# Token stage in 8 chunks of 128 partitions, the last two expert tiles joined by products, overflow rounds behind one branch

## The chip, the cores and the metric

One core of a Trainium2 chip runs the whole kernel. The metric is device microseconds of that core for one execution. Lower is better.

## What is computed

One block of a vision tower on 16 images of 96x96x3: patches of 16x16 with four shifted copies become 576 tokens of width 192, then a Mamba layer and a mixture of 32 experts are added. Cut to what matters here:

```python
x5 = concatenate([x] + shifts(x), -1)            # 5 copies: none, right, left, down, up
tokens = patchify(x5, 16)                        # (16, 36, 3840)
mu, var = mean(tokens), mean((tokens - mu) ** 2)
h = ((tokens - mu) * rsqrt(var + 1e-3) * gamma + beta) @ W + b        # (16, 36, 192)
h = h + mamba(layernorm(h))
# experts: top 2 of 4 groups, top 2 of 8 experts in each, weights comb (576, 32)
xf = layernorm(h).reshape(-1, 192)
a = gelu(einsum('nd,edm->nem', xf, W1) + b1)     # m = 768
y = einsum('nem,emd->ned', a, W2) + b2
h = h + einsum('ne,ned->nd', comb, y)
```

## The kernel before

The tokens stand in 6 tiles of 96 (NT = 6, TP = 96). Five engines run programs of their own, written in order by hand; semaphores join them. SyncE (SP) issues nearly all loads and stores on one queue.

**Token stage.** A patch with its one-pixel border is a window of 18x18x3 = 972 values. Shifted copies read the same window, so the five shifts of W, scaled by gamma, are summed into one effective weight `weff` of 972x192. The host lays the window out as NKC = 9 chunks of KC = 108 partitions. SP loads W (`wsh_s`, five shifts) and the image (`x_s`) in four groups of chunks, LOADS = (0,1), (1,3), (3,6), (6,9): weights of a group, then its image part, then the next group; after them the constants `cst`, parameters `par` and the weights of the Mamba layer, on the same queue. Per chunk DVE makes `weff` in five instructions (L1304, L1307); ACT makes five products with beta (`bprod`, L948) and a scaled square of the image (L956); POOL sums the beta products of a group in five instructions (`bsum`, L1155); DVE sums the squares (L1293). TensorE makes per group a row sum of `weff` and, per chunk, six token products (`token_mm`), accumulated over the chunks; then products for the sums of squares (x6) and for the bias. A matmul of float32 stands as two records in the trace. DVE and POOL then make the normalised tokens `h1`, a layernorm and TensorE's transposes.

**Expert stage.** Tokens are gathered per expert into TILES = 28 tiles of CAP = 128 slots: 8 of fixed experts, 8 full and 8 mixed ones (two experts share the slots) in turn, and 4 mixed ones at the end. For each tile POOL gathers token rows from HBM by an indirect DMA (L1229), TensorE transposes them, computes hidden rows and, after the gelus on ACT, `output(s)`; DVE scales the result into `y_s` (`output_copy`, L1645); POOL adds its rows by indirect DMAs (L1233) into three sums in HBM in turn (`out`, `acc`, `acc2`; semaphores `added[0..2]`). A full tile takes one add, a mixed tile two; an add waits for the one three before it. The slot numbers `idx` and weights `wgt` of four tiles come from `group_slots(g)` on DVE; the last group's (tiles 24 to 27) run in step 20.

**Overflow.** Experts with more tokens than their slots fill up to 19 further tiles. Each engine reads their number and runs `Fori` over two rounds, each behind an `If`, with ten turns written out in a round.

**End.** SP waits for all adds, loads the three sums back in three pieces of two token tiles (nine loads, L503), DVE adds them in two instructions a piece (L1792, L1794), SP stores each piece (L507).

Of the kernel before, what the change touches and what calls it, by code (L numbers as in the profile page):

```python
# [7 lines left out]
ALU = mybir.AluOpType  # L8
# [7 lines left out]
BATCH, IMG, CH, PATCH = 16, 96, 3, 16  # L16
# [6 lines left out]
KC, NKC = 2 * WIN * CH, WIN // 2  # L23
# [28 lines left out]
OVER = 10  # L52
OVER_ROUNDS = -(-MAX_OVER // OVER)
OVER_PAD = OVER * OVER_ROUNDS
# [9 lines left out]
NSUM = 3  # L64
MIXED = sum(len(p) > 1 for p in PARTS)
# [32 lines left out]
CC_N = CC_RANK + RANKED  # L98
# [16 lines left out]
def build_program(nc, x_t, w_sh, gb, consts, params, rows, w_in, w_dt, w_rt, wx, b2, out, acc, acc2, xn, bc, dbg=None):  # L115
# [5 lines left out]
    with ExitStack() as ctx:  # L121
# [121 lines left out]
        calc2 = region([GROUP])  # L243
        pre = region([2, NMC // 2 * CAP])
# [88 lines left out]
        added = [sem(f"added{k}") for k in range(NSUM)]  # L333
        acc_zero, total_ready, stored = sem("acc_zero"), sem("total_ready"), sem("stored")
        ld_total = [sem(f"ld_total{b}") for b in range(NT // 2)]

        x_added, x_turns = sem("x_added"), sem("x_turns")
# [32 lines left out]
        def adds(k):  # L370

            return (adds_to(TILES - 1) + NSUM - 1 - k) // NSUM

# [31 lines left out]
        def turn(i, q, past):  # L405

            return i * OVER + (past + q + 1)

# [10 lines left out]
        PAIRED = STEPS - 3  # L419

# [4 lines left out]
        def _(sp):  # L425
# [54 lines left out]
            def over_weights(i, q, r, done):  # L480

                e = sp.value_load(eidi[0:1, bass.ds(i * OVER + q, 1)], min_val=0, max_val=NE - 1)
                sp.dma_start(slot(r), wx[bass.ds(e, 1)].rearrange("a p c -> p (a c)")).then_inc(done, 16)

            n_over = over_count(sp)
            with sp.Fori(0, OVER_ROUNDS) as i:
                with sp.If(n_over > i * OVER):
                    sp.wait_ge(w2_done, TILES)
                    for q in range(OVER):
                        over_weights(i, q, 0, ld_ring[0])  # L490
                        sp.wait_ge(w2_done, turn(i, q, TILES))
                        sp.sem_inc(x_turns, 1)
                        sp.wait_ge(x_added, i * (16 * OVER) + 16 * (q + 1))
                        sp.sem_inc(x_turns, 1)
# [19 lines left out]
        def _(pe):  # L514
# [379 lines left out]
            for s in range(TILES):  # L894
# [18 lines left out]
            with pe.Fori(0, OVER_ROUNDS) as i:  # L913
                with pe.If(n_over > i * OVER):
                    pe.wait_ge(wgt_ready, GROUPS)
                    pe.wait_ge(idx_ready, GROUP + GROUPS - 1)
                    pe.wait_ge(y_ready, TILES)
                    for q in range(OVER):
                        pe.wait_ge(pfacts_ready, turn(i, q, RANKED))
                        pe.wait_ge(oh_ready, turn(i, q, TILES))  # L920
                        facts_rows(lambda t: pfacts[:, t, 0:GROUP], 0, 0, 1).then_inc(facts_mm, 1)
                        pe.wait_ge(fs_ready, turn(i, q, GROUPS))
                        mm(PS[:, 7, 0:NSEL], fs[:, 0:CAP], sel[:, 0]).then_inc(slot_mm, 1)
                        pe.wait_ge(ld_xg[0], i * (16 * OVER) + 16 * (tile_gathers(0) + q + 1))
# [12 lines left out]
        def _(act):  # L937
# [143 lines left out]
            def over_expert(i, q):  # L1081

                return act.value_load(eidi[0:1, bass.ds(i * OVER + q, 1)], min_val=0, max_val=NE - 1)
# [42 lines left out]
            with act.Fori(0, OVER_ROUNDS) as i:  # L1126
                with act.If(n_over > i * OVER):
                    act.wait_ge(w2_done, TILES)
                    act.wait_ge(slot_mm, GROUPS)
                    for q in range(OVER):  # L1130
                        e = over_expert(i, q)
                        act.wait_ge(facts_mm, turn(i, q, GROUPS))
                        act.copy(fs[:, 0:CAP], PS[:, 7, 0:CAP]).then_inc(fs_ready, 1)
                        act.wait_ge(h_mm, i * (2 * OVER) + 2 * (TILES + q + 1))
                        for m in range(NMC):
                            gelu(0, 0, m, over_bias(e, m), gelu_done)
# [760 lines left out]
```

## Time and profile before

| | us |
|---|---|
| median of 3 runs | 390.85 (388.95 to 392.83) |
| profiled execution | 391.11, span 389.3 |
| TensorE matmul busy | 329.3 (85%) |
| VectorE busy | 256.4 (66%) |
| ScalarE busy | 181.6 (47%) |
| GpSimd busy | 208.3 (54%) |

The profile is of one execution; its span runs from the first to the last instruction, its time includes what lies around it. PE is TensorE's matmuls, PEld its weight loads, DVE VectorE, ACT ScalarE, POOL GpSimd, SP SyncE and SPq its DMA issues. `L1307` is a line of the kernel. A row of the timeline says when the first of a run of like instructions starts and how long the run takes. `[4.62 <-DVE work L1307]` is idle time of the engine before it, and what ended it. PEclk is TensorE's granted clock: 1.00 is 2.4 GHz, 0.50 is 1.2 GHz.

### The profile page before, as it was taken

To read this page: it belongs to the slowest core of one execution; us is meant where nothing else is said; L and a number is where in the kernel's file an instruction comes from. 1 tells how busy PE (TensorE), PEld (TensorE's weight loads), DVE (VectorE), ACT (ScalarE), POOL (GpSimd) and SP (SyncE) were. 2 spreads that over 40 slices of the span, in tenths; PEclk is the share of its full clock that TensorE was granted. 3 is DMA by queue.
4 is the path that set the end of the run, shared out by engine and by line. 5 is a ranking of instruction groups with operands and counts; after the bars stand their busy time and mean duration, and the time that the engine had idled before them with its cause. 6 is when DMAs were issued, how large, how long until landed. Compare 5 with 4: busy or idle time off the path is not lost.

```text
span 389.3 us, 7544 instructions
## 1 busy us (share of the span) xinstructions
PE 329.3 (85%) x2637; PEld 261.8 (67%) x2637; DVE 256.4 (66%) x493; ACT 181.6 (47%) x439; POOL 208.3 (54%) x151
## 2 busy tenths in 40 slices
PE   2779399988999999999852899999999999999910
PEld 1669254777788898898741669887677777755500
DVE  2597745699899899999759876667545552232203
ACT  4694025889758676775000143331444444425400
POOL 3694340529977666768310407276647475754540
PEclk9969669899999999999975589999999999999965
DMA  6984000301343334334995127989769799898236
GB/s 216 274 318 131 0 1 2 125 0 62 122 175 128 127 138 147 139 125 170 395 408 223 30 57 267 279 267 282 191 208 294 240 284 285 278 283 263 23 37 174
DMA packets 21103, 69.77 MB, mean 179 GB/s; under 512 B 2997, under 2 KB 12194, under 8 KB 16746
## 3 DMA queue, kind: packets, MB, share of 16 engines
q1 hardware_dynamic: 15490, 63.71, 45.7%
q0 software_dynamic: 5568, 5.51, 8.7%
q8 instruction: 23, 0.38, 0.4%
q14 instruction: 22, 0.18, 0.1%
HBM read 63.81 MB, written 5.39 MB: 178 GB/s over the span
## 4 chain that ended last, share of the span: by engine, by line
PE 65%; DVE 10%; POOL 9%; DMA 6%; issue 5%; ACT 2%; SPq 1%; ACTq 0%; POOLq 0%; DVEq 0%
PE PS L516 60%; POOL ring L1191 4%; DMA work<-in_w_sh 4%; POOL work L359 3%; PE PS L855 2%; PE PS L801 2%; ACT work L1114 1%; DMA out<-work,idx 1%; DMA un<-acc 1%; PE PS L561 1%; SPq L503 1%; DVE PS L1307 1%; DVE st L1350 1%; PE PS L802 1%; DVE work L1545 1%
## 5 line engine op out<-in xcount | busy, mean ns | idle before, releaser
L516 PE MATMUL PS<-ring,work 72*128 72x144 f32 (+8 forms) x928 | 99.7, 336 | 0.4 <-ACT work L1048 0.4
L516 PEld LDWEIGHTS PS<-ring,work 72*128 72x128 f32 (+4 forms) x928 | 83.8, 157 | 13.6 <-issue 7.8
L516 PE MATMUL PS<-work 128*32 128x192 f32 (+10 forms) x808 | 87.8, 357 | 1.9 <-ACT work L1048 1.4
L516 PEld LDWEIGHTS PS<-work 128*32 128x32 f32 (+6 forms) x808 | 68.4, 152 | 15.5 <-issue 10.6
L359 POOL TENSOR_TENSOR work<-work 128x1152 f32<-128x1152 f32 x23 | 61.5, 2675 | 22.4 <-DVE work L1446 19.2
L1440 DVE TENSOR_TENSOR_SCAN PS<-work,PS 128x1152 f32<-128x1152 f32 x24 | 61.4, 2560 | 5.0 <-PE PS L516 3.9
L1229 POOL DMA_INDIRECT work<-xn,idx x28 | 29.5, 1053 | 57.8 <-issue 20.5
L1114 ACT ACTIVATE work<-PS,par 128x96 f32<-128x96 f32 (+2 forms) x144 | 30.7, 345 | 59.8 <-PE PS L855 59.8
L516 PE MATMUL PS<-work,cst 128*128 128x288 f32 x206 | 56.9, 420 | 1.2 <-POOL work L359 1.0
L516 PEld LDWEIGHTS PS<-work,cst 128*128 128x128 f32 x206 | 38.4, 195 | 11.9 <-POOL work L359 1.6
L1233 POOL DMA_INDIRECT acc<-work,idx x26 | 38.6, 1483 | 11.3 <-issue 8.0
L1029 ACT ACTIVATE work<-work 128x560 f32<-128x560 f32 x48 | 33.9, 754 | 21.2 <-DVE PS L1440 21.2
L1079 ACT ACTIVATE work<-PS,par 128x128 f32<-128x128 f32 x96 | 26.8, 395 | 33.8 <-PE PS L516 33.8
L1041 ACT ACTIVATE work<-work 128x576 f32<-128x576 f32 x48 | 39.0, 860 | 2.9 <-DVE work L1433 2.9
L1446 DVE SCALAR_TENSOR_TENSOR work<-work,PS 128x1152 f32<-128x1152 f32 x24 | 32.5, 1354 | 0.8
L1636 DVE COPY work<-PS 128x256 f32<-128x256 f32 x28 | 11.8, 420 | 30.3 <-PE PS L802 30.2
L1233 POOL DMA_INDIRECT out<-work,idx x14 | 21.5, 1534 | 18.1 <-DVE work L1645 10.9
L1191 POOL TENSOR_TENSOR ring<-cst,work 72x1152 f32<-72x1152 f32 x8 | 17.1, 2150 | 20.8 <-DVE work L1395 15.3
L1545 DVE TENSOR_TENSOR work<-work,cst 96x768 bf16<-96x768 f32 (+3 forms) x40 | 27.6, 710 | 0.3 <-issue 0.2
L1155 POOL TENSOR_TENSOR work<-work 108x576 f32<-108x576 f32 (+2 forms) x20 | 22.0, 1101 | 10.3 <-ACT work L948 7.8
L1654 DVE COPY work<-PS 128x384 f32<-128x384 f32 x24 | 12.3, 552 | 22.2 <-PE PS L516 22.2
L1645 DVE TENSOR_SCALAR work<-PS,wgt 128x192 f32<-128x192 f32 x28 | 11.6, 414 | 16.6 <-PE PS L516 16.4
(183 smaller groups left out, 375.1 us busy)
## 6 DMA issues: line engine op xcount, KB each, us to landing
ring<-in_wx SPq DMA_DIRECT2D x16, 1152.0 KB, 6.3
work<-in_wx SPq DMA_DIRECT2D x16, 1152.0 KB, 8.3
work<-bc SPq DMA_DIRECT2D x24, 576.0 KB, 3.7
work<-in_w_sh SPq DMA_DIRECT2D x2, 1215.0 KB
work<-in_x_t SPq DMA_DIRECT2D x2, 729.0 KB
acc<-zero_s SPq DMA_DIRECT2D x2, 432.0 KB, 8.8
work<-in_w_sh SPq DMA_DIRECT2D x1, 810.0 KB
win_s<-in_w_in SPq DMA_DIRECT2D x1, 768.0 KB
```

The source lines that it names most:

```text
L359: engine.tensor_tensor(p_s[:, k].rearrange("p t n i -> p (t n i)"), w_s[:, k], cc_n[:, k], ALU.mult).then_inc(done, 1)
L516: return pe.matmul(o, a, b, start=start, stop=stop, **k)
L1029: last = act.activation(a_s[:, k, :, n].rearrange("p t (b l) -> p t b l", l=L)[:, :, :, 1:L], d_view[:, j, :, :, 1:L], ACT.Exp, scale=av[: ...
L1041: last = act.activation(th_s[:, k, :, n], s_view[:, j].rearrange("p (t i) -> p t i", t=TGN), ACT.Tanh, scale=av[:, 2, q:q + 1], bias=guard[:])
L1079: act.activation(hT[:, k, m], PS[:, 2 * b + m % 2, (m // 2) * CAP:(m // 2 + 1) * CAP], ACT.Gelu, bias=bias).then_inc(done, 1)
L1114: act.activation(hT[:, k, m, lo:hi], PS[:, 2 * k + b, m // 2 * CAP + lo:m // 2 * CAP + hi], ACT.Gelu, bias=bias_of(m)).then_inc(gelu_done, 1)
L1191: pool.tensor_tensor(b_diag(g).rearrange("p (t n i) -> p t n i", n=NG, i=TGS), ident[0:TGS, 0:TGS].unsqueeze(1).unsqueeze(1).to_broadcast( ...
L1229: pool.indirect_dma_start(tile, None, xn[:], bass.IndirectOffsetOnAxis(ap=idx[:, col:col + 1], axis=0)).then_inc(done, 16)
L1233: pool.indirect_dma_start(sums_v[k][:], bass.IndirectOffsetOnAxis(ap=at_rows, axis=0), src, None, compute_op=ALU.add).then_inc(done, 16)
L1440: dve.tensor_tensor_scan(t1_cols(s), a_s[:, k].rearrange("p t n i -> p (t n i)"), t1_cols(s), 0.0, ALU.mult, ALU.add).then_inc(scan_done, 1)
L1446: dve.scalar_tensor_tensor(out=w_s[:, k], in0=th_s[:, k].rearrange("p t n i -> p (t n i)"), scalar=1.0, in1=t1_cols(s), op0=ALU.add, op1=A ...
L1545: return dve.tensor_tensor(o, pos.to_broadcast([TP, NT, n]), iota.unsqueeze(1).to_broadcast([TP, NT, n]), ALU.is_equal)
```

## The change

Three things change.

The window is padded to 1024 rows on the host and cut into 8 chunks of 128 partitions; the last load group is (6,8).

Tiles 26 and 27 are no longer added in HBM. DVE makes for each a map `ohT` (slot to token: 128 slots by 576 token numbers, 1.0 where equal) when their slot numbers are known. TensorE multiplies it with `y_s` into PSUM for the six token tiles. DVE adds the result to the loaded sums in three further instructions behind all others, and the stores wait for these.

The overflow rounds become one `If` around a loop of 19 turns with one turn written out; the turns use another buffer of `xgT` and `hT`.

```diff
-KC, NKC = 2 * WIN * CH, WIN // 2
+KC, NKC = 128, 8
 LOADS = ((0, 1), (1, 3), (3, 6), (6, NKC))
+LAST = 2
+ADDED = TILES - LAST
...
             n_over = over_count(sp)
-            with sp.Fori(0, OVER_ROUNDS) as i:
-                with sp.If(n_over > i * OVER):
...
+            with sp.If(n_over > 0):
+                sp.wait_ge(w2_done, TILES)
+                with sp.Fori(0, MAX_OVER) as i:
...
             for b in range(NT // 2):
                 two = slice(2 * b, 2 * b + 2)
-                sp.wait_ge(total_ready, 2 * (b + 1))
+                sp.wait_ge(final_ready, b + 1)
                 sp.dma_start(out_v[:, two], h1[:, two]).then_inc(stored, 16)
...
+            def combine(s, tiles, first, last):
+
+                for t in tiles:
+                    ins = mm(PS[0:TP, SUM_BANK[t // 2], (t % 2) * D:(t % 2 + 1) * D], ohT[:, s - ADDED, t * TP:(t + 1) * TP], y_s[:, s % RING],
+                             first and t % 2 == 0, last, skip_group_check=True)
+                    if last and t % 2 == 1:
+                        ins.then_inc(last_mm, 1)
+
+            pe.wait_ge(ohT_ready, LAST)
+            pe.wait_ge(y_ready, TILES - 1)
+            combine(TILES - 2, range(0, 4), True, False)
             output(TILES - 1)
+            pe.wait_ge(y_ready, TILES)
+            combine(TILES - 1, range(0, 4), False, True)
+            combine(TILES - 2, range(4, NT), True, False)
+            combine(TILES - 1, range(4, NT), False, True)
...
-                if s >= 1:
+                if 1 <= s <= ADDED:
                     output_add(s - 1)
-            output_add(TILES - 1)
...
+                for s in range(max(ADDED, g * GROUP), (g + 1) * GROUP):
+                    j, k = s % GROUP, s - ADDED
+                    dve.tensor_tensor(last_idx[:, k:k + 1], f[:, j:j + 1, 0], calc[:, j:j + 1], ALU.add).then_inc(last_ready, 1)
+                    dve.wait_ge(last_ready, k + 1)
+                    dve.tensor_scalar(ohT[:, k], cst[:, CC_TOKEN:CC_TOKEN + N], last_idx[:, k:k + 1], None, ALU.is_equal).then_inc(ohT_ready, 1)
...
+            for b in range(NT // 2):
+                two = slice(2 * b, 2 * b + 2)
+                dve.wait_ge(total_ready, 2 * b + 2)
+                dve.wait_ge(last_mm, b + 1)
+                dve.tensor_tensor(h1[:, two], PS[0:TP, SUM_BANK[b], 0:2 * D].rearrange("p (t d) -> p t d", t=2), h1[:, two],
+                                  ALU.add).then_inc(final_ready, 1)
...
-    p = p.transpose(2, 4, 5, 0, 1, 3).reshape(NKC, KC, N).transpose(1, 0, 2)
+    p = np.pad(p.transpose(2, 4, 5, 0, 1, 3).reshape(WINDOW, N), ((0, NKC * KC - WINDOW), (0, 0)))
+    p = p.reshape(NKC, KC, N).transpose(1, 0, 2)
```

On DVE, the third and the last group of the token stage stand so before; `work` is SBUF, `gbs` holds gamma, `PS` is PSUM:

```order
L1304 TENSOR_SCALAR PS<-work,gbs 108x192 x3
L1307 SCALAR_TENSOR_TENSOR PS<-work,gbs,PS 108x192 x9
L1307 SCALAR_TENSOR_TENSOR work<-work,gbs,PS 108x192 x3
L1293 TENSOR_TENSOR PS<-work,PS 108x2x288 x2
L1304 TENSOR_SCALAR PS<-work,gbs 108x192 x3
L1307 SCALAR_TENSOR_TENSOR PS<-work,gbs,PS 108x192 x9
L1307 SCALAR_TENSOR_TENSOR work<-work,gbs,PS 108x192 x3
L1293 TENSOR_TENSOR PS<-work,PS 108x2x288 x5
```

and so in the changed kernel:

```order
L1325 TENSOR_SCALAR PS<-work,gbs 128x192 x3
L1328 SCALAR_TENSOR_TENSOR PS<-work,gbs,PS 128x192 x9
L1328 SCALAR_TENSOR_TENSOR work<-work,gbs,PS 128x192 x3
L1314 TENSOR_TENSOR PS<-work,PS 128x2x288 x2
L1325 TENSOR_SCALAR PS<-work,gbs 128x192 x2
L1328 SCALAR_TENSOR_TENSOR PS<-work,gbs,PS 128x192 x6
L1328 SCALAR_TENSOR_TENSOR work<-work,gbs,PS 128x192 x2
L1314 TENSOR_TENSOR PS<-work,PS 128x2x288 x4
```

The order stays; the last group loses one chunk's instructions. On TensorE the changed kernel ends its last two tiles so (L862 are the transposes of a mixed tile's hidden rows, the rows with 96x192 the new joining products, those with 64x192 `output`):

```order
L523 MATMUL PS<-work 64x384 x8
L523 MATMUL PS<-work 64x192 x12
L862 MATMUL PS<-cst,work 128x128 x6
L523 MATMUL PS<-work 96x192 x4
L523 MATMUL PS<-work 64x192 x12
L523 MATMUL PS<-work 96x192 x8
```

Four joining products stand ahead of the output of tile 27, eight behind it. On POOL the kernel before ends its adds so, with the overflow count read behind them:

```order
L1233 DMA acc<-work,idx 704x192 x2
L1233 DMA out<-work,idx 704x192
L1233 DMA acc<-work,idx 704x192 x2
L1233 DMA out<-work,idx 704x192
L1233 DMA acc<-work,idx 704x192 x2
L1233 DMA out<-work,idx 704x192
L415 TENSOR_LOAD eidi
```

and in the changed kernel so:

```order
L1254 DMA acc<-work,idx 704x192 x2
L1254 DMA out<-work,idx 704x192
L1254 DMA acc<-work,idx 704x192 x2
L422 TENSOR_LOAD eidi
```

The last row of adds holds both adds of tile 25; the four adds of tiles 26 and 27, which stood behind them, are gone.

## Rows read from the trace of the kernel before

**Rows 1.** Page, chain that ended last: share of the span by engine

```profile
PE 65%; DVE 10%; POOL 9%; DMA 6%; issue 5%; ACT 2%; SPq 1%; ACTq 0%; POOLq 0%; DVEq 0%
```

**Rows 2.** Chain of waits, 0 to 40 us: start us, us, what

```profile
3.31 14.07 DMA work<-in_w_sh
...
22.30 16.97 PE PS L516 x84
```

**Rows 3.** Timeline of PE, token stage: start us, us, then the instructions

```profile
13.59 4.08 PE L516 MATMUL PS<-work 108*96 108x193 f32 x24
...
32.22 1.14 PE L516 MATMUL PS<-work,ones 108*96 108x192 f32 x6
33.20 6.05 PE L516 MATMUL PS<-work 108*96 108x193 f32 x36
```

**Rows 4.** Timeline, DVE's first instructions on groups 1 and 2

```profile
9.27 0.74 DVE L1304 TENSOR_SCALAR PS<-work,gbs 108x192 f32<-108x192 f32 x2 [1.70 <-DMA work<-in_w_sh]
...
17.41 1.06 DVE L1304 TENSOR_SCALAR PS<-work,gbs 108x192 f32<-108x192 f32 x3 [4.28 <-DMA work<-in_w_sh]
```

**Rows 5.** Windows: stretch, length, busy of engines, PEclk, DMA share, GB/s

```profile
8.00:10.00 2.00, 2.00 (x7) 1.77 (x7) 0.73 (x2) 1.86 (x6) 1.71 (x3) 1.00 1.07 268
...
18.00:20.00 2.00, 0.00 (x0) 0.00 (x0) 1.93 (x7) 2.00 (x7) 1.37 (x1) 1.00 0.80 318
20.00:22.00 2.00, 0.00 (x0) 0.00 (x0) 1.93 (x7) 2.00 (x7) 1.71 (x3) 0.89 0.81 335
22.00:24.00 2.00, 1.70 (x5) 1.53 (x6) 1.90 (x5) 2.00 (x6) 1.86 (x2) 0.50 0.76 298
```

**Rows 6.** Page, DMA issues: count, KB each, median us to landing

```profile
ring<-in_wx SPq DMA_DIRECT2D x16, 1152.0 KB, 6.3
...
work<-in_w_sh SPq DMA_DIRECT2D x2, 1215.0 KB
work<-in_x_t SPq DMA_DIRECT2D x2, 729.0 KB
```

**Rows 7.** Windows, the first 10 us and while expert weights load

```profile
0.00:10.00 10.00, 2.29 (x7) 2.09 (x8) 3.04 (x9) 4.50 (x11) 3.41 (x11) 1.00 0.69 218
...
194.00:196.00 2.00, 0.36 (x3) 0.03 (x1) 1.93 (x10) 0.00 (x0) 0.62 (x1) 1.00 1.04 438
```

**Rows 8.** Chain of waits, 340 to 390 us

```profile
373.81 4.14 DMA out<-work,idx
...
378.04 0.34 SPq L503
...
385.70 0.56 DVE h L1792
...
386.29 0.55 DVE h L1794
```

**Rows 9.** Timeline of POOL, sums of the beta products

```profile
7.27 9.23 POOL L1155 TENSOR_TENSOR work<-work 108x192 f32<-108x192 f32 x10 [5.64 <-ACT work L948]
18.63 15.37 POOL L1155 TENSOR_TENSOR work<-work 108x576 f32<-108x576 f32 x10 [2.12 <-ACT work L948]
```

**Rows 10.** Timeline, second add of tile 25 and output copy of tile 27

```profile
365.91 1.42 POOL L1233 DMA_INDIRECT acc<-work,idx  x1 [0.31 <-issue]
...
370.86 0.42 DVE L1645 TENSOR_SCALAR work<-PS,wgt 128x192 f32<-128x192 f32 x1 [3.38 <-PE PS L516]
```

**Rows 11.** Line L1233 in 340 to 390 us, issue to landing

```profile
DMA to landing us min/median/max: 3.1/4.0/6.0
```

**Rows 12.** Page, groups of instructions: POOL's gathers over the whole span

```profile
L1229 POOL DMA_INDIRECT work<-xn,idx x28 | 29.5, 1053 | 57.8 <-issue 20.5
```

**Rows 13.** Groups by form: count, busy us, mean ns, idle before

```profile
L1155 POOL TENSOR_TENSOR work<-work 108x384 f32<-108x384 f32 x5 | 5.0, 999 | 0.7
...
L1406 DVE TENSOR_SCALAR work<-work 128x576 f32<-128x576 f32 x2 | 0.9, 450 | 0.0
...
L1725 DVE TENSOR_TENSOR h<-PS,h 96x1152 f32<-96x1152 f32 x1 | 1.3, 1344 | 0.0
```

**Rows 14.** Timeline, the output copy that follows the last group's slots

```profile
331.38 0.42 DVE L1645 TENSOR_SCALAR work<-PS,wgt 128x192 f32<-128x192 f32 x1 [1.40 <-PE PS L516]
```

More of the change, by code:

```diff
@@ L97 @@
 CC_RANK = CC_NUM + RANKED
-CC_N = CC_RANK + RANKED
+CC_TOKEN = CC_RANK + RANKED
+CC_N = CC_TOKEN + N
 GC_G, GC_B, GC_CNT = 0, NKC * NSH, 2 * NKC * NSH
@@ L403, in slots_step, with turn @@
             return (1, 1, GROUP + 1)[g] if g <= 2 else (g - 1) * GROUP
-        def turn(i, q, past):
-            return i * OVER + (past + q + 1)
+        def turn(i, past, each=1):
+            return i * each + (past + 1) * each
         def tile_gathers(r):
@@ L419, in build_program @@
         PAIRED = STEPS - 3
+        SUM_BANK = (0, 1, 5)
         block = ctx.enter_context(nc.Block())
@@ new lines, in _ @@
+            with pe.If(n_over > 0):
+                pe.wait_ge(wgt_ready, GROUPS)
+                pe.wait_ge(idx_ready, GROUP + GROUPS - 1)
+                with pe.Fori(0, MAX_OVER) as i:
+                    pe.wait_ge(pfacts_ready, turn(i, RANKED))
+                    pe.wait_ge(oh_ready, turn(i, TILES))
+                    facts_rows(lambda t: pfacts[:, t, 0:GROUP], 0, 0, 1).then_inc(facts_mm, 1)
+                    pe.wait_ge(fs_ready, turn(i, GROUPS))
+                    mm(PS[:, 7, 0:NSEL], fs[:, 0:CAP], sel[:, 0]).then_inc(slot_mm, 1)
+                    pe.wait_ge(ld_xg[0], turn(i, tile_gathers(0), 16))
+                    token_transposes(PS[:, 6], xg[:, 0]).then_inc(xgT_mm, 1)
+                    pe.wait_ge(xgT_ready, turn(i, TILES))
+                    pe.wait_ge(ld_ring[0], turn(i, NE // NSLOT, 16))
+                    hidden_of(0, 1, h_mm)
+                    pe.wait_ge(gelu_done, i * NMC + (gelus(TILES) + NMC))
+                    for m in range(NMC):
+                        last = mm(PS[:, 4, 0:D], hT[:, 1, m], w2_rows(0, m), m == 0, m == NMC - 1)
+                    last.then_inc(w2_done, 1)
+                    pe.wait_ge(y_ready, turn(i, TILES))
+                    pe.sem_inc(x_turns_pe, 1)
@@ L1125, in _ @@
             n_over = over_count(act)
[L1126 to L1136, printed above, removed]
-                        act.wait_ge(w2_done, turn(i, q, TILES))
-                        act.sem_inc(x_turns, 1)
+            with act.If(n_over > 0):
+                act.wait_ge(w2_done, TILES)
+                act.wait_ge(slot_mm, GROUPS)
+                with act.Fori(0, MAX_OVER) as i:
+                    e = over_expert(i)
+                    act.wait_ge(facts_mm, turn(i, GROUPS))
+                    act.copy(fs[:, 0:CAP], PS[:, 7, 0:CAP]).then_inc(fs_ready, 1)
+                    act.wait_ge(h_mm, turn(i, TILES, 2))
+                    for m in range(NMC):
+                        gelu(1, 1, m, over_bias(e, m), gelu_done)
+                    act.wait_ge(w2_done, turn(i, TILES))
+                    act.sem_inc(x_turns_act, 1)
         @block.gpsimd
@@ L1259, in _ @@
                     token_rows(s + AHEAD)
-                if s >= 1:
+                if 1 <= s <= ADDED:
                     output_add(s - 1)
-            output_add(TILES - 1)
             pool.wait_ge(eid_ready, 1)
             n_over = over_count(pool)
-            with pool.Fori(0, OVER_ROUNDS) as i:
-                with pool.If(n_over > i * OVER):
-                    for k in range(NSUM):
-                        pool.wait_ge(added[k], 16 * adds(k))
-                    for q in range(OVER):
-                        pool.wait_ge(idx_ready, turn(i, q, GROUP + GROUPS - 1))
-                        gather(xg[:, 0], TILES, ld_xg[0])
-                        pool.wait_ge(y_ready, turn(i, q, TILES))
-                        add(y_s[:, 0], idx[:, TILES:TILES + 1], 0, x_added)
-                        pool.wait_ge(x_added, i * (16 * OVER) + 16 * (q + 1))
+            with pool.If(n_over > 0):
+                for k in range(NSUM):
+                    pool.wait_ge(added[k], 16 * adds(k))
+                with pool.Fori(0, MAX_OVER) as i:
+                    pool.wait_ge(idx_ready, turn(i, GROUP + GROUPS - 1))
+                    gather(xg[:, 0], TILES, ld_xg[0])
+                    pool.wait_ge(y_ready, turn(i, TILES))
+                    add(y_s[:, 0], idx[:, TILES:TILES + 1], 0, x_added)
+                    pool.wait_ge(x_added, turn(i, 0, 16))
+                    pool.sem_inc(x_turns_pool, 1)
         @block.vector
```

109 lines of the change are left out of this document (45 added, 64 removed).

## The prediction, made before the changed kernel ran

> **What bounds the kernel now.** I read the chain of waits first, since the changed parts lie in the first tenth of the program and in its last 25 us. Over the whole span it is 65% TensorE [rows 1]. Two stretches are not plain TensorE work. At the start the third weight load ends the wait of 14.07 us; DVE then builds three chunks of effective weights, and from 22.30 one chain of 84 matmul records runs [rows 2]. At the end nothing computes: POOL's last indirect add is issued at 373.81, lands 4.14 us later, SP issues nine loads of the three partial sums from 378.04, and the last pair of sums on DVE starts at 385.70 [rows 8].
>
> TensorE's own rows for the token stage [rows 3] show where the time goes. Group 1 (two chunks) ends at 13.59 + 4.08 = 17.67, then TensorE is idle for 4.62 us. Group 2 (three chunks, the row sum and the tokens) takes from 22.30 [rows 2] to 32.22, 9.92 us. Group 3, the same work, takes from 32.22 to 33.20 + 6.05 = 39.25, 7.03 us. The difference of 2.89 us is the clock: 0.89 in 20 to 22 us and 0.50 in 22 to 24 [rows 5], that is, the lower level (1.2 GHz) after the idle stretch. So one chunk costs TensorE 7.03 / 3 = 2.34 us at the full level. DVE waits 4.28 us for the weights of group 2, has them at 17.41 [rows 4], and TensorE starts 22.30 - 17.41 = 4.89 us later.
>
> **Token stage: what moves and what it costs.** The same window of 972 values per patch, cut 9 x 108 before, is cut 8 x 128 with 52 rows of zeros. Shapes in the free dimension stay, so I price an instruction on 128 partitions like one on 108. The last group has two chunks for three. The bytes per chunk grow by 128/108. From the sizes in [rows 6] (405 KB of weights and 243 KB of image per chunk, now 480 and 288), what must arrive before group 2 can start is 6 x 405 + 3 x 243 = 3159 KB before and 6 x 480 + 3 x 288 = 3744 KB after. By bytes alone the load would come later. But the present loads don't fill the DMA engines. Just after group 2's landing, with group 3 and more still queued, the share is 0.80 and 0.81 at 318 and 335 GB/s; in 8 to 10 us it is 1.07 at only 268 GB/s [rows 5]. Between the landing of group 1's weights (9.27, [rows 4]) and of group 2's (17.41) only 486 + 1215 KB = 1.74 MB of this stage's data were due, 214 GB/s, less than what the engines moved. So part of the engines serves later loads (constants, parameters) early, and then idles. A load of 128 rows for the experts shows what all engines do: 438 GB/s at a share of 1.04 [rows 7].
>
> The Trainium skill (DMA: Bandwidth & Descriptors, "Why a DMA increments its semaphore by 16 and not by 1") says that a load is spread over the largest number of engines up to 16 that divides its slowest dimension: 12 for 108 rows and 16 for 128. A share of 12/16 = 0.75 is what it would give where only such loads run, and the trace's 0.80 is near it. By it alone each engine has 8 rows for 9, group 2's weights would come at about 8/9 of their time, 15.5, and the sum would be 1.5 us smaller.
>
> By the rows: up to group 1's weights 3 x 480 + 288 = 1728 KB = 1.77 MB are due; the first 10 us move 218 GB/s on the mean [rows 7], so with nothing overtaking they are there at 8.1, and I take 8.5; at the latest 9.27 grows by 128/108 to 11.0. Then 576 + 1440 KB = 2.06 MB are due: 4.8 us at 438 GB/s, 6.5 at 318 (18 to 20 us, [rows 5]), 9.6 at 214. The landing is thus between 13.3 and 20.6. I take 8.5 + 5.5 = 14.0, near the expert load, as its rows have the same 128 partitions and several KB. Then:
> - TensorE starts group 2 at 14.0 + 4.89 = 18.9, for 22.30: -3.4 us.
> - One chunk less in the last group: -2.34 us.
> - Group 1 now runs from about 12.1 to 16.9, so TensorE idles 2.0 us for 4.62. I take it that the clock then stays up: -2.89 us. If it falls anyway, this term is nothing.
> Together -8.6 us; the token products end at 18.9 + 5 x 2.34 = 30.6 for 39.25. At a landing of 15.4 with the clock down the stage gains 4.3 us (the high side I allow), at 13.3 it gains 9.3.
>
> What runs beside it must not become last. POOL sums the bias products: group 2 and 3 take 15.37 us for ten [rows 9], 1.54 each; the two smaller groups end at 7.27 + 9.23 = 16.5. After: 16.5 + 5 x 1.54 = 24.2, then five of the two-chunk form at about 1.1 (0.999, [rows 13], and the gap) end at 29.7. TensorE wants them at 30.6 + about 1.1 for the 12 small squares products, 31.7. So 2 us of cover, and each further microsecond won ahead of it is lost beyond that. ACT's squares end with ten products for fifteen, before POOL, and are covered too. All that comes later hangs on the embedded tokens and moves with them one for one.
>
> **The end: what goes and what comes.** Before, 40 indirect adds: one for each of 16 full tiles, two for each of 12 mixed. Four go (tiles 26 and 27). The last add kept is the second of tile 25, at 365.91 [rows 10]; four follow it. An add takes 3.1 to 6.0 us from issue to landing, 4.0 in the median [rows 11]. So SP may start its loads at 365.91 + 4.0 = 369.9 for 378.04 (369.0 to 371.9 by the ends): -8.1. The nine loads and their last landing cost 385.70 - 378.04 = 7.66 as before: 377.6. DVE's last pair is 386.29 + 0.55 - 385.70 = 1.14 more.
> Added behind it: three sums from PSUM, 96x384. A 96x1152 one from PSUM takes 1344 ns [rows 13], a third is 448, and 550 is what a 96x384 one takes from SBUF [rows 8]; three are 1.4 to 1.75, I take 1.7, all on the path, since the code runs them after all the pairs. The stores follow closer together, three in 1.2 us where they were 1.9 us apart: 0.2. The way from the last sum to the end of the span is 389.3 - 386.84 = 2.4, as before. End: 377.6 + 1.1 + 1.7 + 0.2 + 2.4 = 383.0 for 389.3: -6.2 us.
>
> What hides the joining products. Each is two records at about 168 ns (36 in 6.05 us, [rows 3]), 12 products 4.0 us. Four stand ahead of output(27), 1.35 us; the copy of that tile ended at 370.86 + 0.42 [rows 10] and so ends by 372.6; the remaining eight, 2.7 us, end by 375.3, over 2 us before the last load lands at 377.6. At the lower clock the twelve take 4 us more and end at 379.3, 0.6 us after DVE could use them: that is the price without the cover. DVE's maps come with the last group of slots: two 128x576 compares at 450 ns (the nearest form from SBUF, [rows 13]) or up to 672 (half of the PSUM row of 1344), and two small adds, 1.4 us (1.2 to 1.9) with gaps. They stand ahead of the copy of tile 19's output, before which DVE idles 1.40 us until 331.38 [rows 14]: at most 0.5 us on that copy, which TensorE needs only for output(21). I put 0.2 in the sum. Without that idle stretch they cost 1.4.
> The constants grow by 128x576 values, 288 KB, about 0.7 us of loading at 438 GB/s, needed only at the transposes 15 us later: nothing. The overflow rounds ran not once: POOL's gathers number 28, one a tile [rows 12]. A skipped branch for two skipped rounds lies in POOL's and DVE's idle time: nothing.
>
> **Sum.** -8.6 - 6.2 + 0.2 = -14.6 us. The profiled execution took 391.11, 0.26 over the median of the three; 391.1 - 14.6 = **376.5**.
>
> **The rivals.**
> - The load comes at 15.4 or a little later (318 GB/s is a limit of memory, not of engines; for it: the windows of this stage stay at or under 335; against it: the expert loads), and the clock falls in the idle stretch. The stage gains 4.3 or less: 381. Chance 0.19. The eight ninths of the Trainium skill's page (DMA: Bandwidth & Descriptors, the same section) give a landing like this, 1.5 us dearer than the forecast if the clock stays up.
> - Bytes decide: 3744 KB for 3159 at the pace at which they were delivered, landing at about 20. TensorE starts at 24.9, ends at 24.9 + 11.7 + 2.9 = 39.5: no gain, and 385.2 in all. Against it is the idle share in [rows 5]. Chance 0.07.
> - The join pays nothing: the last kept add lands late behind other traffic, or the joining products or the three sums on DVE are last by 6 us. The traffic is gone by then, and the products are covered by 2 us. 376.5 + 6.2 = 382.7. Chance 0.07.
> - Slower: an overflow tile is counted. The one branch then runs all 19 turns, where before a round had ten. A turn is a chain of an expert load (6.3 us to landing, [rows 6]), a tile's products and an add (4.0): over 12 us, so over 230 us in all, near 610. It decides from a single overflow tile; [rows 12] shows none for these inputs. With other unforeseen losses, chance 0.03.
> - The forecast: 0.64, its own range 373 to 379.5.
>
> **How the numbers follow.** The likeliest is 376.5. The low end, 372.5, is the early landing (0.7 more), an early last add (0.9), short sums (0.3) and about 2 us by which the runs shown differ from their median. The high end, 383, takes in the first and the third rival; left out are the byte-bound case, the slow one and a rest. This kernel's change of 1% is about what a measurement tells from none, so faster means under 387. The four cases that gain hold 0.97; 0.02 of them I leave to a byte-bound case that loses a little more and ends within 1%, and 0.01 of the last case ends there too: faster 0.95, within 1% 0.03, slower 0.02.
>
> **What would show it.** Right: DVE's third wait for weights ends near 14, the DMA share while it waits is near 1; TensorE's group 2 starts near 18.9 at a granted clock of 1.00; the token products end near 31; 36 adds; SP's loads start 8 us before earlier against the last tile's output than they stood; three sums at the end, each near 0.5. Wrong: group 2's weights at 16 or later, a clock of 0.50 in the token products, TensorE waiting for POOL's sums, or a final wait of DVE for TensorE.

## The result, and the profile of the changed kernel

| | before | after |
|---|---|---|
| median, us | 391.17 (388.95 to 392.83, 4 runs) | 372.61 (372.32 to 373.44, 4 runs) |
| ratio | | 0.9529 [0.9485, 0.9574] |
| span of the profiled execution | 389.3 | 370.7 |
| its mean granted clock | 0.914 | 0.943 |

The forecast was 376.5. The gain is 18.6 us where 14.6 were forecast; 372.61 lies at the very bottom of the range, 0.1 us above its low end. Some executions of a kernel come out more than 1.5% above its fastest one; they are left out of the medians and the ratios below.

The page of the changed kernel: the span, the busy time of TensorE, the granted clock in 40 slices, the chain by engine, the groups of adds, the instruction queues.

```profile
span 370.7 us, 7514 instructions
...
PE 326.5 (88%) x2647; PEld 260.5 (70%) x2647; DVE 256.6 (69%) x494; ACT 179.4 (48%) x433; POOL 201.2 (54%) x147
...
PEclk9998598999999999999965589999999999999999
...
q8 instruction: 21, 0.34, 0.4%
q14 instruction: 16, 0.13, 0.1%
...
PE 59%; DVE 14%; POOL 8%; DMA 7%; issue 7%; ACT 2%; SPq 2%; POOLq 0%; ACTq 0%; DVEq 0%
...
L1254 POOL DMA_INDIRECT acc<-work,idx x24 | 36.1, 1503 | 11.0 <-issue 7.2
...
L1254 POOL DMA_INDIRECT out<-work,idx x12 | 18.6, 1553 | 15.6 <-DVE work L1671 9.0
```

TensorE's share of the chain falls from 65% [rows 1] to 59%. The adds number 24 + 12 = 36.

The timeline of the token stage (start, length, instructions, and what ended the wait), answering to [rows 2 to 4, 9]:

```profile
8.46 0.74 DVE L1325 TENSOR_SCALAR PS<-work,gbs 128x192 f32<-128x192 f32 x2 [0.83 <-DMA work<-in_w_sh]
...
12.78 4.08 PE L523 MATMUL PS<-work 128*96 128x193 f32 x24
13.36 1.06 DVE L1325 TENSOR_SCALAR PS<-work,gbs 128x192 f32<-128x192 f32 x3 [1.03 <-DMA work<-in_w_sh]
...
18.25 1.22 PE L523 MATMUL PS<-work,ones 128*96 128x192 f32 x6 [1.38 <-DVE work L1328]
...
25.84 4.09 PE L523 MATMUL PS<-work 128*96 128x193 f32 x24
...
30.73 1.20 PE L523 MATMUL PS<-work,ones 128*96 128x192 f32 x6
```

The windows of the same stage, as in [rows 5]: length, busy time of the five engines, granted clock, DMA share, GB/s:

```profile
8.00:10.00 2.00, 2.00 (x7) 1.77 (x7) 1.49 (x4) 2.00 (x6) 1.65 (x3) 1.00 1.09 458
...
14.00:16.00 2.00, 2.00 (x14) 1.99 (x13) 1.93 (x7) 2.00 (x8) 1.71 (x3) 1.00 1.02 426
...
18.00:20.00 2.00, 1.75 (x11) 1.59 (x12) 1.90 (x5) 2.00 (x6) 1.71 (x3) 1.00 1.00 408
```

The weights of group 2 are there at 13.36 instead of 17.41, DVE's wait for them is 1.03 us instead of 4.28 [rows 4], and TensorE starts on them at 18.25 instead of 22.30 [rows 2]. It idles 18.25 - (12.78 + 4.08) = 1.39 us instead of 4.62 and stays at 1.00, the upper level (2.4 GHz). The token products end at 25.84 + 4.09 = 29.93 instead of 39.25: 9.3 us earlier. In these windows the DMA engines are full at 408 to 458 GB/s, where [rows 5] had 268 GB/s at a full share or 318 at 0.80.

The chain of waits from 342 us on, answering to [rows 8]:

```profile
342.30 8.93 DMA out<-work,idx
...
355.47 3.02 DMA acc<-work,idx
...
358.67 0.34 SPq L510
...
362.51 3.07 DMA un<-acc
...
365.60 0.57 DVE h L1817
```

And the timeline there: the first map of DVE, the last kept adds, the output copies of tiles 26 (357.22) and 27 (361.45), the joining products and the three sums from PSUM.

```profile
320.20 0.52 DVE L1631 TENSOR_SCALAR work<-cst,work 128x576 f32<-128x576 f32 x1
...
321.49 0.42 DVE L1671 TENSOR_SCALAR work<-PS,wgt 128x192 f32<-128x192 f32 x1 [0.15 <-PE PS L523]
...
352.03 1.41 POOL L1254 DMA_INDIRECT out<-work,idx  x1 [2.84 <-DMA out<-work,idx]
...
355.47 1.42 POOL L1254 DMA_INDIRECT acc<-work,idx  x1 [0.31 <-issue]
...
357.22 0.42 DVE L1671 TENSOR_SCALAR work<-PS,wgt 128x192 f32<-128x192 f32 x1 [1.03 <-PE PS L523]
...
361.45 0.42 DVE L1671 TENSOR_SCALAR work<-PS,wgt 128x192 f32<-128x192 f32 x1 [3.81 <-PE PS L523]
361.92 2.84 PE L523 MATMUL PS<-work 128*96 128x192 f32 x16 [0.52 <-DVE work L1671]
...
366.66 1.48 DVE L1824 TENSOR_TENSOR h<-PS,h 96x384 f32<-96x384 f32 x3
```

SP's loads start 19.4 us earlier (358.67 for 378.04). The last joining product ends at 361.92 + 2.84 = 364.76, ahead of the last pair of sums at 365.60, so the products are covered. The span's 18.6 us divide as follows.

| stretch | before | after | change | forecast |
|---|---|---|---|---|
| start to the end of the token products | 39.25 | 29.93 | -9.3 | -8.6 |
| from there to the issue of tile 25's last add | 326.66 | 325.54 | -1.1 | +0.2 |
| from that issue to the end of the span | 23.39 | 15.23 | -8.2 | -6.2 |

### The profile page after: what moved, and what is told of

It reads as the page before. It is cut to its first block, busy times and chain, and to the rows that moved or that the text cites. A ratio compares the mean times of both kernels' runs of the same rounds, so it can differ in the third digit from the quotient of the medians.

```text
span 370.7 us, 7514 instructions
## 1 busy us (share of the span) xinstructions
PE 326.5 (88%) x2647; PEld 260.5 (70%) x2647; DVE 256.6 (69%) x494; ACT 179.4 (48%) x433; POOL 201.2 (54%) x147
## 4 chain that ended last, share of the span: by engine, by line
PE 59%; DVE 14%; POOL 8%; DMA 7%; issue 7%; ACT 2%; SPq 2%; POOLq 0%; ACTq 0%; DVEq 0%
PE PS L523 54%; POOL ring L1212 4%; POOL work L366 3%; DMA work<-in_w_sh 3%; DMA out<-work,idx 2%; PE PS L808 2%; DVE PS L1328 1%; ACT work L1136 1%; PE PS L568 1%; PE PS L862 1%; DVE PS L1314 1%; SPq L510 1%; DVE st L1371 1%; DMA un<-acc 1%; DMA acc<-work,idx 1%
## 5 line engine op out<-in xcount | busy, mean ns | idle before, releaser
L366 POOL TENSOR_TENSOR work<-work 128x1152 f32<-128x1152 f32 x23 | 62.4, 2717 | 21.4 <-DVE work L1467 21.2
L1254 POOL DMA_INDIRECT acc<-work,idx x24 | 36.1, 1503 | 11.0 <-issue 7.2
L1212 POOL TENSOR_TENSOR ring<-cst,work 72x1152 f32<-72x1152 f32 x8 | 17.1, 2150 | 20.3 <-DVE work L1416 14.8
L1254 POOL DMA_INDIRECT out<-work,idx x12 | 18.6, 1553 | 15.6 <-DVE work L1671 9.0
L1176 POOL TENSOR_TENSOR work<-work 128x384 f32<-128x384 f32 (+2 forms) x20 | 20.0, 999 | 8.4 <-ACT work L970 5.7
```

The lines of the kernel that those rows point to most:

```text
L366: engine.tensor_tensor(p_s[:, k].rearrange("p t n i -> p (t n i)"), w_s[:, k], cc_n[:, k], ALU.mult).then_inc(done, 1)
L1212: pool.tensor_tensor(b_diag(g).rearrange("p (t n i) -> p t n i", n=NG, i=TGS), ident[0:TGS, 0:TGS].unsqueeze(1).unsqueeze(1).to_broadcast( ...
L1254: pool.indirect_dma_start(sums_v[k][:], bass.IndirectOffsetOnAxis(ap=at_rows, axis=0), src, None, compute_op=ALU.add).then_inc(done, 16)
```

## The experiments

Medians are in us, ratios are to the kernel before on the same chip, with the 95% interval. The experiments ran on three chips, so where two of them are compared and their chips differ, the ratios are the safer measure; one percent is 3.9 us.

### The parts one by one

**1. undo_token.** The changed kernel with the old cut.

```diff
-KC, NKC = 128, 8
+KC, NKC = 108, 9
```

> The changed kernel (372.6) with the window cut 9 x 108 again, join and branch as changed. The account read from the two traces (the token products end 9.3 us earlier, 0.6 more by the clock behind them): about 382.5, group 2's weights at 17.4 and the clock at 0.50 in the token products. Rival, that part of the token stage's gain would be lost elsewhere (POOL's sums last): 379 or less. Rival, that the two parts depend on each other: outside 380.5 to 384.

Measured: 381.67 (381.19 to 385.58), 0.979 [0.9703, 0.9877]. As expected. Its profile has TensorE's group 2 near where the kernel before has it (22.83 for 22.30), and the token products end at 32.42 + 6.06 = 38.48. From the timeline of PE, and the window at the lower clock:

```profile
22.83 1.28 PE L523 MATMUL PS<-work,ones 108*96 108x192 f32 x6 [3.29 <-DVE work L1328]
...
32.42 6.06 PE L523 MATMUL PS<-work 108*96 108x193 f32 x36
```

```profile
24.00:26.00 2.00, 2.00 (x8) 1.77 (x7) 1.86 (x6) 2.00 (x5) 1.86 (x2) 0.50 0.87 341
```

**2. undo_join.** The changed kernel, with all 28 tiles added in HBM again.

```diff
-ADDED = TILES - LAST
+ADDED = TILES
...
-            combine(TILES - 2, range(0, 4), True, False)
             output(TILES - 1)
-            combine(TILES - 1, range(0, 4), False, True)
-            combine(TILES - 2, range(4, NT), True, False)
-            combine(TILES - 1, range(4, NT), False, True)
...
-                sp.wait_ge(final_ready, b + 1)
+                sp.wait_ge(total_ready, 2 * (b + 1))
```

The three sums from PSUM go too.

> The changed kernel with all 40 adds in HBM and the old end, 8 x 128 and the branch as changed. The two traces put 8.7 us on the end: 381.3 (380.5 to 382). The price of the prediction, 6.2 less 0.2, would give 378.6. Rival, that the join pays nothing: 372 to 374.

Measured: 379.99 (379.95 to 383.14, 3 runs), 0.9756 [0.9656, 0.9856]. By the ratio that is 381.0, as expected. The token products end at 30.02, as in the changed kernel, and the loads at the end start at 367.37, 8.7 us later than there.

**3. undo_both.** Both edits together: of the change only the single branch is left, and 288 KB more of constants to load.

> Only the overflow branch and the longer constants are left of the change. Theory: they cost and give nothing, 390.5 to 391.5, like the kernel before. Rival: the branch gives part of the 3.9 us that the prediction lacked: 387 to 389, with the missing time in the stretch between the last add and the loads.

Measured: 390.1 (388.13 to 391.23, 10 runs), 0.9982 [0.9944, 1.0019], between the two outcomes that were named.

So in medians the cut is worth 381.67 - 372.61 = 9.1, the join 7.4, both 17.5; by the ratios it is 2.6, 2.3 and 4.5 percent. By either count the two parts and the whole differ by 1.0 to 1.4 us, which is inside the intervals: they add up. The branch is worth 0.18% by the ratio, 0.7 us, and the interval allows anything from a gain of 2.2 to a loss of 0.7. Its profile says more than that. The chain at the end of undo_both:

```profile
372.66 3.02 DMA out<-work,idx
...
375.77 0.34 SPq L510
...
379.61 3.05 DMA un<-acc
...
382.68 0.57 DVE h L1811
```

The last add needs 3.02 us for 4.14 [rows 8], and from SP's first load to DVE's last pair it is 6.91 us for 7.66. The landing is no scatter: in the eight other kernels with the single branch whose chain ends through the last add it takes 2.95 to 3.05 us, and in the three with the two rounds (before, and the two below that hold the clock) 4.14, 4.76 and 4.07. The stretch behind it is 7.66, 7.54 and 7.93 us in these three, and 6.8 to 7.2 in the others but for one of 8.3 (run 4). The DMA view of the kernel before in 372 to 383 us names what is different; columns are packets, MB, share of 16 engines:

```profile
q1 hardware_dynamic: 1369, 0.98, 32.9%
q0 software_dynamic: 240, 0.15, 15.9%
q8 instruction: 2, 0.03, 1.3%
q14 instruction: 4, 0.03, 1.0%
```

The same view of undo_both in 371 to 381 us:

```profile
q1 hardware_dynamic: 1526, 1.09, 37.6%
q0 software_dynamic: 227, 0.14, 14.3%
```

With the rounds, code is loaded while the end waits; in undo_both none is. Narrower windows sharpen this for the landing: between the issue of the last add and SP's first load each of the three kernels with rounds loads three blocks of code (0.04 MB), and each of the nine others none. Behind it the split is less clean. The three load one block more before the last pair of sums, but so do undo_token, run 4 and run 5, whose stretches are 7.17, 8.34 and 7.07 us. What only the three have there is a gap in SP's issues: its eighth load follows the seventh by 0.81 us, elsewhere by 0.5.

The change in landing and loads is 1.1 + 0.75 = 1.9 us. That the kernels with rounds land later is shown by all twelve profiles; that the loading of code is what delays them is argued from these views. It was not varied by itself, and the medians neither show nor exclude the 1.9 us.

### What in the cut pays

**4. cut_9x112.** Is it that the rows are a multiple of 16?

```diff
-KC, NKC = 128, 8
+KC, NKC = 112, 9
```

> The changed kernel with the window cut 9 x 112 (nine chunks as before, rows a multiple of 16). If the spread of the loads over engines is what pays, group 2's weights land before 14, the clock stays at 1.00 and only the ninth chunk comes back: 2.34 us on TensorE, or 2.1 on POOL's sums: 374 to 375.5. If the smaller number of chunks is what pays, it stays near undo_token: 380 or more.

Measured: 380.06 (378.8 to 384.27, 6 runs), 0.9708 [0.9637, 0.9779]. A miss. DVE's wait for group 2 and a window of it:

```profile
17.21 1.06 DVE L1325 TENSOR_SCALAR PS<-work,gbs 112x192 f32<-112x192 f32 x3 [3.32 <-DMA work<-in_w_sh]
```

```profile
14.00:16.00 2.00, 2.00 (x8) 1.73 (x8) 0.00 (x0) 0.92 (x2) 1.71 (x3) 1.00 1.00 259
```

All engines are busy, as the spread over 16 wanted, but they move 259 GB/s for 426 in the changed kernel's same window. From 6 to 18 us its windows lie between 253 and 286 GB/s. A full share doesn't mean full speed.

**5. load_128_cut_108.** The computation is cut 9 x 108; only the transfers have 128 rows, 20 of them zeros.

```diff
-KC, NKC = 128, 8
+KC, NKC = 108, 9
...
-        x_s = region([NKC, N], KC)
-        wsh_s = region([NKC, NSH, D], KC)
+        x_l = region([NKC, N])
+        w_l = region([NKC, NSH, D])
+        x_s, wsh_s = x_l[0:KC], w_l[0:KC]
...
-                sp.dma_start(wsh_s[:, lo:hi], w_sh[:, lo:hi]).then_inc(ld_w[g], 16)
-                sp.dma_start(x_s[:, lo:hi], x_t[:, lo:hi]).then_inc(ld_x[g], 16)
+                sp.dma_start(w_l[:, lo:hi], w_sh[:, lo:hi]).then_inc(ld_w[g], 16)
+                sp.dma_start(x_l[:, lo:hi], x_t[:, lo:hi]).then_inc(ld_x[g], 16)
```

> The changed kernel computing in 9 chunks of 108, but each load brings 128 rows (20 of zeros, not used), so its loads have the shape of 8 x 128 and 12% more bytes in all. If the 128 rows of the transfers are what pays, group 2's weights land near 13.4 as in the changed kernel, each packet of 11520 B takes its short time, the clock stays up, and only the ninth chunk comes back, 2.3 us: 374.9 (374 to 376). If it is the number of chunks or of bytes, it is at undo_token's 381.7 or above.

Measured: 376.68 (375.61 to 377.38), 0.9604 [0.9545, 0.9662]. DVE's wait and a window:

```profile
12.91 1.06 DVE L1326 TENSOR_SCALAR PS<-work,gbs 108x192 f32<-108x192 f32 x3 [1.02 <-DMA work<-in_w_sh]
```

```profile
12.00:14.00 2.00, 2.00 (x15) 2.00 (x14) 1.06 (x3) 2.00 (x5) 1.74 (x2) 1.00 1.04 435
```

This is the cleanest run of all. More bytes than before, the same nine chunks, and the weights of group 2 come at 12.91 for 17.94 in undo_token: the shape of the transfer alone brings the landing. With it come 381.67 - 376.68 = 5.0 us between medians of two chips, or 1.9% (7.3 us) between the ratios, whose intervals don't overlap. The products end at 31.85, so the ninth chunk costs 1.9 us in the stage. In medians this kernel is 4.1 us behind the changed one, by the ratios 2.9, a little more than the 374 to 376 that were expected. Its profile shows part of what comes on top: in the expert stage TensorE once waits 1.5 us for a gather of token rows, which it doesn't in the changed kernel; so it does in run 4, for 1.3 us. Why is not shown.

**6. cut_8x126** and **7. cut_8x124.** Eight chunks, as many as the change has, with two and four rows fewer.

```diff
-KC, NKC = 128, 8
+KC, NKC = 126, 8
```

```diff
-KC, NKC = 128, 8
+KC, NKC = 124, 8
```

> 8 chunks as changed, 126 rows. 126 = 14 x 9. If a load uses the largest number of engines that divides its rows and each keeps the 26 GB/s it has with 9 rows (12 engines, 108 rows) or 8 (16 engines, 128 rows), it moves about 365 GB/s and group 2's weights land 1 to 2 us later than in the changed kernel, most of it hidden: 373 to 375. If any shape but 128 rows shares the way into SBUF, as 112 rows did (250 to 270 GB/s at a full share), the landing is near 16.5 and the time 376 to 379.

> 8 chunks as changed, 124 rows = 4 x 31: the same bytes within 3%. If the number of engines is the largest divisor up to 16, only 4 serve a load at about 26 GB/s each, 104 GB/s: the 6.1 MB of the stage need 58 us and the kernel takes 395 to 410. If nearly all engines share it whatever the count, 372 to 378.

Measured: 383.32 (381.01 to 383.99), 0.9761 [0.9697, 0.9824]; and 419.68 (418.85 to 420.51, 2 runs), 1.0708 [1.0625, 1.0791]. The windows of 126 rows, and then of 124:

```profile
14.00:16.00 2.00, 2.00 (x14) 1.92 (x13) 0.02 (x1) 1.06 (x2) 1.71 (x3) 1.00 0.96 211
```

```profile
18.00:20.00 2.00, 0.00 (x0) 0.00 (x0) 0.00 (x0) 0.00 (x0) 0.00 (x0) 1.00 0.25 104
```

With 124 rows a quarter of the engines works: the weights of group 2 land at 44.24, and the kernel is 7% slower than the one before, 9 us beyond the 395 to 410 that were expected. The Trainium skill (DMA: Bandwidth & Descriptors, "Why a DMA increments its semaphore by 16 and not by 1") spreads a load over the largest divisor up to 16: 16 engines for 128 and 112 rows, 14 for 126, 12 for 108, 4 for 124. The shares of 1.00, 1.00 and 0.25 for 128, 112 and 124 rows agree. For the other two the agreement is partial: 108 rows show 0.80 at 18 to 20 us but 1.07 at 8 to 10 [rows 5], and 126 rows 0.96 here, where 14 of 16 are 0.88.

The number of engines doesn't decide the time. Taking the share as busy engines, 128 rows move 408 / 16 = 26 GB/s in each and 124 rows 104 / 4 = 26, but 112 rows only 259 / 16 = 16 and 126 rows 211 / (0.96 x 16) = 14 in their slowest window (211 to 328 GB/s from 6 to 20 us). The 126 rows land at 19.36, later than the 17.21 of 112 rows. I had expected 126 near the changed kernel, so this is a second miss. Why full engines are slow at these counts stays open.

### The clock's share

**8. before_held_clock** and **9. before_held_clock_28.** The kernel before, with 16 or 28 filler products ahead of group 2, which write PSUM columns that nothing reads.

```diff
+FILL = 16
...
+                if g == 2:
+                    for _ in range(FILL):
+                        mm(PS[0:TP, 2, 400:512], x_s[:, 0, 0:TP], weff[:, 0, 0:112], False, False, skip_group_check=True)
```

> The kernel before with 16 products (128 rows less, 112 columns) into unused PSUM columns between TensorE's groups 1 and 2, where it idles 4.6 us. Nothing else changes, and the weights of group 2 still land at 17.4. If the idle stretch costs the clock, the token products end 2.9 us earlier at a clock of 1.00: 388 (ratio 0.993). If the clock would have been low anyway, or POOL's sums are next, under 1 us: 390 to 391.

> The kernel before with 28 products between groups 1 and 2 for 16, enough to run up to the start of group 2. The 16 ended 2 us before it, and the clock fell to 0.50 at 22.5 for 3.4 us all the same. If the idle stretch is what lowers it, there is no 0.50 ahead of 40 us now and the token products end 1.5 us earlier than in undo_both (38.41): 388.7. If not, no change: 390 to 391.

Measured: 389.64 (388.41 to 392.35, 8 runs), 0.9971 [0.9928, 1.0015]; and 389.7 (388.27 to 392.84, 12 runs), 1.0007 [0.9977, 1.0037]. The same window in the first and in the second:

```profile
24.00:26.00 2.00, 2.00 (x8) 1.72 (x8) 1.94 (x5) 2.00 (x6) 1.86 (x2) 0.50 0.85 320
```

```profile
24.00:26.00 2.00, 2.00 (x15) 2.00 (x14) 1.96 (x7) 2.00 (x6) 1.83 (x2) 1.00 0.92 339
```

Sixteen fillers end 2.0 us ahead of group 2, and the clock still falls to 0.50. Twenty-eight reach up to it; the clock holds, group 2 takes from 22.24 to 29.10, 6.9 us, where undo_both needs 8.6, and the token products end at 36.14 for 38.41 there. So the lower clock costs group 2 some 1.8 us there (2.9 in the profile of before). The idle stretch ahead of group 2 is what costs the clock in this kernel: filling all of it held the clock, filling part of it didn't. In the medians the gain doesn't show, in either kernel: 388 had been expected for the first, if the clock held, and 388.7 for the second.

### How many tiles to join

**10. join_one.** Only tile 27 is joined.

```diff
-LAST = 2
+LAST = 1
...
-            combine(TILES - 2, range(0, 4), True, False)
             output(TILES - 1)
             pe.wait_ge(y_ready, TILES)
-            combine(TILES - 1, range(0, 4), False, True)
-            combine(TILES - 2, range(4, NT), True, False)
-            combine(TILES - 1, range(4, NT), False, True)
+            combine(TILES - 1, range(0, NT), True, True)
```

> The changed kernel with only tile 27 joined by products; tile 26's two adds in HBM stay. If the landing of the last add starts the loads, they start at the landing of an add issued about 2.6 us behind tile 26's copy (357.2 in the changed kernel's profile), near 363.0 for 358.7: 376.5 (375.5 to 377.5). If the end is set by TensorE's products or by the sums: 372 to 373.

Measured: 380.69 (378.02 to 381.05), 0.9739 [0.9679, 0.9798]. A miss, by 4 us. Its timeline at the end:

```profile
361.05 0.42 DVE L1667 TENSOR_SCALAR work<-PS,wgt 128x192 f32<-128x192 f32 x1 [1.03 <-PE PS L523]
...
367.12 0.34 SPq L510 DMA_DIRECT2D h<-out  x1
```

The loads start 6.07 us behind the copy of tile 26's output, where with two tiles joined they start 358.67 - 357.22 = 1.45 behind it: 4.6 us are the missing join. The rest, 361.05 - 357.22 = 3.8 us, had been lost long before the place of the edit: DVE has the last slot numbers at 323.78, against 319.95 in the changed kernel. Most of it arises between 30 and 106 us, where the granted clock is 0.56 for 0.75 at 40 to 50 us and 0.66 for 0.83 at 60 to 70. It isn't one odd execution: all four runs have a mean clock of 0.924 to 0.929, where the changed kernel has 0.939 to 0.943. Whether the edit or the chip does it the run doesn't separate, so the price of one tile less is shown as 4.6 us in the profile, and not in the median.

**11. sums_by_piece.** Two of the three sums per piece no longer wait for the third load.

```diff
-                dve.wait_ge(ld_total[b], 16 * NSUM)
+                dve.wait_ge(ld_total[b], 32)
                 dve.tensor_tensor(h1[:, two], h1[:, two], h2[:, two], ALU.add).then_inc(total_ready, 1)
                 dve.wait_ge(total_ready, 2 * b + 1)
+                dve.wait_ge(last_mm, b + 1)
+                dve.tensor_tensor(h1[:, two], PS[0:TP, SUM_BANK[b], 0:2 * D].rearrange("p (t d) -> p t d", t=2), h1[:, two],
+                                  ALU.add).then_inc(total_ready, 1)
+                dve.wait_ge(total_ready, 2 * b + 2)
+                dve.wait_ge(ld_third[b], 16)
                 dve.tensor_tensor(h1[:, two], h1[:, two], un[:, two], ALU.add).then_inc(final_ready, 1)
```

> The changed kernel with the PSUM sum of a piece made between its two others, as soon as the first two loads of the piece are there; the third load has a semaphore of its own, and pieces 0 and 1 are stored while piece 2 still loads. Behind the last landing stands one DVE sum of 0.55 us for two and then three of 0.5: 2.0 us less, 370.6. If TensorE's joining products are last (they end at 364.8, the last load at 365.6): 371.5 or more.

Measured: 374.74 (371.89 to 375.63, 6 runs), 0.9605 [0.956, 0.965]. Not the gain that was expected. Its timeline:

```profile
365.93 0.55 DVE L1818 TENSOR_TENSOR h<-h 96x384 f32<-96x384 f32 x1
366.52 0.55 DVE L1821 TENSOR_TENSOR h<-PS,h 96x384 f32<-96x384 f32 x1
367.10 0.55 DVE L1825 TENSOR_TENSOR h<-h,un 96x384 f32<-96x384 f32 x1
```

From 362.61 on the nine sums stand back to back. The wait for the loads has turned into a queue on DVE: the last sum ends at 367.65, 9.2 us behind SP's first load (358.43), for 9.5 in the changed kernel, a gain of 0.25 us.

**12. join_three.** The edit of 11, and tile 25 joined as well.

```diff
-LAST = 2
+LAST = 3
...
-            combine(TILES - 2, range(0, 4), True, False)
+            combine(TILES - 3, range(0, 4), True, False)
             output(TILES - 1)
+            combine(TILES - 2, range(0, 4), False, False)
```

> The kernel with the sums by piece and tile 25 joined too. The loads start at tile 24's last add, about 355.3, but TensorE has six more products of 0.34 us in a stretch in which it never waits long, and its last ends near 366.8. If TensorE is next in line, 371.5 to 372.5, later than with two tiles; if the landing alone matters, 367 to 368.

Measured: 374.47 (373.04 to 378.2), 0.962 [0.9551, 0.9689]. Its timeline:

```profile
357.51 0.34 SPq L511 DMA_DIRECT2D h<-out  x1
...
359.91 8.32 PE L524 MATMUL PS<-work 128*96 128x192 f32 x60
...
365.74 0.55 DVE L1823 TENSOR_TENSOR h<-PS,h 96x384 f32<-96x384 f32 x1 [0.77 <-PE PS L524]
```

A miss too: 371.5 to 372.5 had been expected. The last slot numbers come at 322.04 here and at 319.95 in the changed kernel. Counted from them the loads start 35.5 us later for 38.7, so the third tile does bring them forward by 3.2 us. But now DVE waits for TensorE, whose products run to 359.91 + 8.32 = 368.23, and the last sum, which ends at 370.17, stands 48.1 us behind the slot numbers for 48.2 in the changed kernel and 47.4 in run 11. The third tile brings nothing: the wait for the loads has become a wait for the products. No kernel here was clearly faster than the changed one.

## Why the prediction was right, and where not

- **The landing of group 2's weights**: forecast 14.0 by the pace of the 128-row expert load, measured 13.36. Group 1's weights came at 8.46 for the 8.5 that were taken, and the 2.06 MB behind them took 4.90 us for 5.5, that is 421 GB/s. (At 438 GB/s they take 4.7 us, not the 4.8 of the prediction's low bound.) Run 5 shows that the shape of the transfer does it. The rival by which bytes decide is out: in run 5 the bytes grow by 128/108 with no chunk saved, and the load is early all the same. So is the rival with a limit of memory at 318 GB/s, by the windows of 408 to 458.
- **TensorE's start at 18.9, end at 30.6**: measured 18.25 and 29.93. The 4.89 us from landing to start stayed 4.89. The chunk less is 2.34 us by the old group 3; group 3 of two chunks now runs from 25.18 to 29.93, 4.75 us for 7.03.
- **The clock, -2.89**: it did stay up, and group 2 takes 6.93 us (18.25 to 25.18) for 9.92. But 2.89 was read from one execution; runs 1, 3 and 9 put the term at 1.6 to 1.8 us within the stage. In medians it couldn't be seen alone, so it isn't shown that the whole kernel gained it.
- **POOL's cover of 2 us**: too large. Its sums end at 30.03 and TensorE's bias products start at 30.73: 0.7 us of cover. The term of the sum was right at nothing, but of one microsecond more won ahead of it only 0.7 would have reached the end of the stage.
- **The maps on DVE, 0.2 us**: the copy behind them waited 0.15 us for TensorE, so they are hidden. **The joining products** ended at 364.76 for the loads' 365.6: 0.8 us of cover instead of 2, since the loads came faster than put. The rival that the join pays nothing is out by run 2.
- **The end, -6.2**: the mechanism was right, the size was off. From tile 25's last add the span has 15.2 us, forecast 17.1. The landing took 3.0 for 4.0, the loads up to the last pair 6.93 for 7.66, the pair and the three sums 2.54 (365.60 to 368.14) for 2.84.
- **The term that was missing is the branch, priced at "nothing".** I had looked for its cost in the idle time of POOL and DVE, and kept the landing and the loads of the old end. The landing is shorter in every kernel without the written-out rounds, and with the loads it is 1.9 us in the profile of undo_both. So 1.7 of the 2.0 us by which the end beat its forecast stand in a stretch that the branch changes; that loaded code is the reason is argued, and the medians don't show it.
- **Between the token stage and the end** another 1.3 us are missing from my sum. The changed kernel's lead of 9.3 us is 9.5 at 102.20 (for 111.69), 10.0 at 220.70 (for 230.71), 9.9 at 336.26 (for 346.12) and 10.4 at the last kept add. About half of the growth thus comes before 221 us and half among the last adds, and nothing here shows a cause.
- **Luck in the number.** The three differences from the forecast all have one sign: 0.7 us in the token stage, 1.3 between, 2.0 at the end, 4.0 in all. The range held 372.61 by 0.1 us, and only because its low end had 2 us in it for the scatter of runs, which is not what used them up.

## To carry to other kernels

Read the GB/s beside the DMA share: with 112 rows the loads ran at 60% of the speed of 128 rows with a full share, and the number of rows in the transfer, not the bytes, was what to change, by padding. Try that where a wait for loads sits on the chain. Where the tail of a kernel is a chain of scattered adds, its last links can move to an engine that idles there, up to the point where that engine's chain meets the loads. And where engines wait at the end, look for loads of code that never runs: it may cost more than the time of its skipped instructions.

## What was not expected of the hardware

- Padding the rows of a load from 108 to 128 made it faster (group 2 at 12.91 for 17.94 with the same nine chunks), while 112 and 126 rows gained little or lost (17.21 and 19.36) at a share near 1, and 124 rows fell to a quarter of the engines.
- An indirect add behind the expert weights is slow. The one issued at 342.30 landed 8.93 us later, with the engines at a share of 1.00 to 1.04 in 345 to 349 us by the hardware queue's loads, and POOL's add at 352.03 waited 2.84 us for it. Alone, an add lands in 3.0. It now stands on the chain that ends last, and wasn't tried.
- Code that is skipped seems to cost time: with the written-out rounds, which never ran, the last add lands in 4.07 to 4.76 us instead of 2.95 to 3.05, and three blocks of code are loaded meanwhile instead of none. Of the 1.9 us between two profiles the ratio shows 0.7, with zero inside its interval.
